# One softmax head of four turned by TensorE in the larger tiles; two value banks and a spread output projection in the small tiles

### What is the reference?

```python
# layer 0 attention, x: (1, 1024, 256), G=4, QPG=4, D=128
q = (x @ wq + bq).reshape(b, t, G, QPG, D).transpose(0, 2, 3, 1, 4)
kv = (x @ wkv + bkv).reshape(b, t, G, 1, 2 * D).transpose(0, 2, 3, 1, 4)
k, v = (kv[..., :D], kv[..., D:])
q = q + pe
k = k + pe
scores = jnp.einsum('bgqtd,bgksd->bgqts', q, k) / math.sqrt(D)
scores = jnp.where(causal, scores, -jnp.inf)
probs = jax.nn.softmax(scores, axis=-1)
out = jnp.einsum('bgqts,bgksd->btgqd', probs, v).reshape(b, t, G * QPG * D)
return out @ wo
```

### Which lines change?

In the larger tiles the last head of each group of four (u % 4 == 3) is normalised by GpSimd and turned by TensorE in two halves, one step apart, both through the first bank of psT; the transposing DMA takes the other three. In the small tiles the odd value groups up to G = 13 go to the second bank of psS, so a group waits for the emptying of the one two before it. The output projection of the first three tiles moves to the fourth bank of psS, one head a step from step 12 on and four in the last, instead of four heads in each of steps 21 to 24.

```diff
+        def by_pe(u):
+            return u < UT or u % QPG == QPG - 1
         def chunks(i):
-            return [(c, min(4, i + 1 - c)) for c in range(0, i + 1, 4)]
+            k = min(4, i + 1) if i < TURN else -(-(i + 1) // 2)
+            return [(c, min(k, i + 1 - c)) for c in range(0, i + 1, k)]
         def pv_bank(G):
+            if G % 2 and G <= GT - 3:
+                return psS[:, 1, :]
             return psT[:, 1, :] if G > GT and G % 2 else psO[:, :]
+        NSPREAD = TURN - 1
+        def wo_bank(i):
+            return psS[:, 3, 0:E] if i < NSPREAD else psM[:, 0:E]
+        def pv_before(G):
+            if G % 2:
+                return G - 2 if G <= GT - 3 or G > GT + 1 else G - 1 if G < GT else -1
+            return G - 1 if G == GT else G - 2
...
+            if by_pe(u):
+                for m, (c, k) in enumerate(chunks(unit(u)[0])):
+                    turn_at.setdefault(u + LAG + m - (1 if u >= UT else 0), []).append((u, c, k, n_))
+                    n_ += 1
+        def turn_bank(u, n_):
+            return psT[:, 0 if u >= UT else n_ % 2, :]
...
# SyncE: only units that are not by_pe are turned by DMA
+                if not by_pe(u):
+                    sp.wait_ge(p_hi, dma_units[u])
+                    sp.wait_ge(p_lo, dma_units[u])
...
# GpSimd
-                if u < UT:
+                if by_pe(u):
                     pool.wait_ge(rinv_ready, u + 1)
...
# TensorE
+                for u, c, k, n_ in turn_at.get(st_, []):
+                    pe.wait_ge(normed, pe_units[u])
+                    if n_ >= 2:
+                        pe.wait_ge(pT_lo, n_ if n_ > chunk_end[UT - 1] else n_ - 1)
+                    for b in range(k):
+                        ins = te.transpose(turn_bank(u, n_)[:, b * P:(b + 1) * P],
+                                           probs[:, u % 4, (c + b) * P:(c + b + 1) * P], ident[:, :])
+                    ins.then_inc(pT_ps, 1)
...
-                        if G >= 1:
-                            pe.wait_ge(oT_lo, G if G <= GT else G - 1)
+                        if pv_before(G) >= 0:
+                            pe.wait_ge(oT_lo, pv_before(G) + 1)
...
+                i, part = tile_at(st_, 12, HQ - QPG + 1)
+                if i is not None and i < NSPREAD:
+                    if part % QPG == 0:
+                        pe.wait_ge(oT_lo, NG * i + part // QPG + 1)
...
+                    for h in range(part, HQ if part == HQ - QPG else part + 1):
+                        ins = three(wo_bank(i), oT[:, 0, h, :], oT[:, 1, h, :], wo_hl[:, 0, h, :], wo_hl[:, 1, h, :],
+                                    h == 0, h == HQ - 1)
```

More of the change, by code:

```diff
@@ L52, in build_program @@
     GT = TURN * NG
-    NTURN = 4
+    NTURN = QPG - 1
     with ExitStack() as ctx:
@@ L128, in build_program @@
         h_hl = slot(0, 1).bitcast(BF16).rearrange("p (w k n) -> p w k n", w=2, k=KE)
-        p_hl = slot(1, 3).bitcast(BF16).rearrange("p (s j w n) -> p s j w n", s=NTURN, j=NT, w=2)
+        p_hl = slot(1, 3)[:, 0:NTURN * NT * P].bitcast(BF16).rearrange("p (s j w n) -> p s j w n", s=NTURN, j=NT, w=2)
         wgu_f = slot(6, 7).rearrange("p (k n) -> p k n", k=KE)
@@ L338, in pv_bank @@
         def pv_bank(G):
+            if G % 2 and G <= GT - 3:
+                return psS[:, 1, :]
             return psT[:, 1, :] if G > GT and G % 2 else psO[:, :]
-        chunk_end = []
-        for u in range(NU):
-            chunk_end.append((chunk_end[-1] if u else 0) + len(chunks(unit(u)[0])))
+        NSPREAD = TURN - 1
[5 more added lines that the diff above has]
+            return G - 1 if G == GT else G - 2
+        chunk_end, pe_units, dma_units = [], [], []
+        turn_at = {}
+        n_ = 0
+        for u in range(NU):
+            if by_pe(u):
+                for m, (c, k) in enumerate(chunks(unit(u)[0])):
+                    turn_at.setdefault(u + LAG + m - (1 if u >= UT else 0), []).append((u, c, k, n_))
+                    n_ += 1
+            chunk_end.append(n_)
+            pe_units.append((pe_units[-1] if u else 0) + (1 if by_pe(u) else 0))
+            dma_units.append(u + 1 - pe_units[-1])
+        def turn_bank(u, n_):
+            return psT[:, 0 if u >= UT else n_ % 2, :]
         proj = [("k", g, n) for n in (0,) for g in range(NG)] + [("v", i, 0) for i in range(NT // 2)]
@@ L446, in _ @@
                 G = u // QPG
[L447 to L452, removed]
+                if not by_pe(u):
+                    sp.wait_ge(p_hi, dma_units[u])
+                    sp.wait_ge(p_lo, dma_units[u])
+                    sp.wait_ge(pv, G - 1)
+                    sp.dma_start_transpose(
+                        pT[:, G % 2, 0:i + 1, :, h % QPG, :].rearrange("p j w n -> p (j w) n"),
+                        p_hl[:, h % QPG, 0:i + 1, :, :].rearrange("p j w n -> p (j w n)")).then_inc(turned[h % QPG], 16)
                 if u == 7 * HQ - 2:
@@ L711, in weights_high @@
                     s.activation(wdn[:, 0, 1:3, :], wdn_f[:, 1:3, :], ACT.Copy).then_inc(w_hi, 1)
-            nh = [0]
             def attention(st_):
@@ L723, in attention @@
                                  pv_bank(G).rearrange("p (h n) -> p h n", h=QPG), ACT.Copy).then_inc(oT_hi, 1)
-                if LAG <= st_ < UT + LAG:
-                    u = st_ - LAG
+                for u, c, k, n_ in turn_at.get(st_, []):
                     i, h = unit(u)
@@ L729, in attention @@
                         act.wait_ge(pv, G - 1)
[L730 to L735, removed]
+                    act.wait_ge(pT_ps, n_ + 1)
+                    s.activation(pT[:, G % 2, c:c + k, 0, h % QPG, :],
+                                 turn_bank(u, n_)[:, 0:k * P].rearrange("p (k n) -> p k n", k=k),
+                                 ACT.Copy).then_inc(pT_hi, 1)
                 if st_ < NU:
@@ L740, in attention @@
                     act.wait_ge(negmax_ready, u + 1)
-                    if u >= UT + 4:
-                        act.wait_ge(p_lo, u - UT - 3)
+                    if u >= 4 and by_pe(u - 4):
+                        act.wait_ge(pT_ps, chunk_end[u - 4])
                     elif u >= 4:
-                        act.wait_ge(pT_ps, chunk_end[u - 4])
+                        act.wait_ge(p_lo, dma_units[u - 4])
                     s.activation(probs[:, u % 4, 0:w], psS[:, 2 * (u % 2):2 * (u % 2) + 2, :]
@@ L748, in attention @@
                         .then_inc(exp_done, 1)
-                if UT + 1 <= st_ <= NU:
+                if UT + 1 <= st_ <= NU and not by_pe(st_ - 1):
                     u = st_ - 1
@@ L752, in attention @@
                     act.wait_ge(rinv_ready, u + 1)
-                    if u >= UT + NTURN:
-                        act.wait_ge(turned[u % NTURN], 16 * ((u - UT) // NTURN))
-                    s.activation(p_hl[:, u % NTURN, 0:i + 1, 0, :],
+                    if u >= UT + QPG:
+                        act.wait_ge(turned[h % QPG], 16 * ((u - UT) // QPG))
+                    s.activation(p_hl[:, h % QPG, 0:i + 1, 0, :],
                                  probs[:, u % 4, 0:(i + 1) * P].rearrange("p (j n) -> p j n", n=P), ACT.Copy,
@@ L1081, in weights_low @@
                     v.tensor_tensor(wdn[:, 1, 1:3, :], wdn_f[:, 1:3, :], wdn[:, 0, 1:3, :], ALU.subtract).then_inc(w_lo, 1)
-            nl = [0]
             mx8, neg, zsum, top4, den, rr = (small[:, 20:28], small[:, 28:29], small[:, 29:30],
@@ L1092, in attention @@
                     dve.wait_ge(exp_done, u + 1)
-                    if u >= UT + 4:
-                        dve.wait_ge(p_hi, u - UT - 3)
+                    if u >= 4 and by_pe(u - 4):
+                        dve.wait_ge(normed, pe_units[u - 4])
                     elif u >= 4:
-                        dve.wait_ge(normed, u - 3)
+                        dve.wait_ge(p_hi, dma_units[u - 4])
                     v.reciprocal(rinv[:, u % 4:u % 4 + 1], rowsum[:, u % 4:u % 4 + 1]).then_inc(rinv_ready, 1)
@@ L1111, in attention @@
                         .then_inc(negmax_ready, 1)
-                if UT + 2 <= st_ <= NU + 1:
+                if UT + 2 <= st_ <= NU + 1 and not by_pe(st_ - 2):
                     u = st_ - 2
                     i, h = unit(u)
[L1115 to L1118, removed]
+                    dve.wait_ge(p_hi, dma_units[u])
+                    if u >= UT + QPG:
+                        dve.wait_ge(turned[h % QPG], 16 * ((u - UT) // QPG))
+                    v.scalar_tensor_tensor(out=p_hl[:, h % QPG, 0:i + 1, 1, :],
                                            in0=probs[:, u % 4, 0:(i + 1) * P].rearrange("p (j n) -> p j n", n=P),
-                                           scalar=rinv[:, u % 4:u % 4 + 1], in1=p_hl[:, u % NTURN, 0:i + 1, 0, :],
+                                           scalar=rinv[:, u % 4:u % 4 + 1], in1=p_hl[:, h % QPG, 0:i + 1, 0, :],
                                            op0=ALU.mult, op1=ALU.subtract).then_inc(p_lo, 1)
-                if LAG <= st_ < UT + LAG:
-                    u = st_ - LAG
```

(40 more changed lines are left out.)

### What does the profiler show before the change?

The page is one execution under the profiler, slowest core; times in us unless marked ns, Lnnn a source line. Parts: engine busy times, 40 slices in busy tenths (PEclk is TensorE's granted clock), DMA queues, the critical chain, the costliest instruction groups (busy, mean ns, idle before and its releaser), DMA issues.

```text
span 767.9 us, 12032 instructions
## 1 busy us (share of the span) xinstructions
PE 593.4 (77%) x4296; PEld 374.8 (49%) x4296; DVE 521.1 (68%) x1169; ACT 373.5 (49%) x775; POOL 170.9 (22%) x176
## 2 busy tenths in 40 slices
PE   2857996769797887978977867997974545679997
PEld 1322443546464543634433424785743344457775
DVE  6766775676767887888887774455886534646665
ACT  2443435555656776677576572144344120364442
POOL 3044765323343000000000000233443010242000
PEclk8799997999899998999999997999987655679999
DMA  8400100000001475787888866540056770000000
GB/s 323 163 1 0 31 29 7 1 2 1 2 1 47 88 120 99 136 153 119 161 170 165 144 116 155 146 207 1 2 126 176 146 96 10 0 1 8 8 16 27
DMA packets 173274, 61.50 MB, mean 80 GB/s; under 512 B 161264, under 2 KB 168736, under 8 KB 172448
## 3 DMA queue, kind: packets, MB, share of 16 engines
q1 hardware_dynamic: 164768, 60.22, 34.9%
q10 hardware_dynamic: 8448, 0.53, 0.8%
HBM read 29.27 MB, written 4.19 MB: 44 GB/s over the span
## 4 chain that ended last, share of the span: by engine, by line
PE 38%; DVE 29%; ACT 13%; issue 9%; SPq 5%; DMA 3%; POOL 3%; ACTq 0%; DVEq 0%; POOLq 0%
PE psS L1441 18%; PE psO L1441 7%; PE psM L1441 7%; DVE negmax L1109 6%; ACT wq_region L745 3%; ACT q_region L755 3%; SPq L502 2%; DVE q_region L1118 2%; PE psT L1441 2%; POOL q_region L563 2%; SPq L491 2%; PE psT L1553 2%; PE psT L1837 1%; ACT wkv_region L722 1%; DVE wkv_region L1102 1%
## 5 line engine op out<-in xcount | busy, mean ns | idle before, releaser
L1441 PE MATMUL psS<-k_region,q_region 128*128 128x512 bf16 (+5 forms) x896 | 173.2, 329 | 39.0 <-ACT wq_region L745 22.7
L1441 PEld LDWEIGHTS psS<-k_region,q_region 128*128 128x128 bf16 x896 | 85.9, 103 | 108.3 <-ACT wq_region L745 30.8
L745 ACT ACTIVATE wq_region<-psS,negmax 128x128 f32<-128x128 f32 (+7 forms) x128 | 94.8, 741 | 89.8 <-DVE negmax L1109 88.9
L1109 DVE TENSOR_REDUCE negmax<-psS 128x1 f32<-128x128 f32 (+7 forms) x128 | 95.4, 745 | 21.2 <-PE psS L1441 21.0
L1441 PE MATMUL psO<-pt_region,v_region 128*128 128x512 bf16 x276 | 80.1, 403 | 18.2 <-DVE wkv_region L1102 18.2
L1118 DVE SCALAR_TENSOR_TENSOR q_region<-wq_region,rinv,q_region 128x640 bf16<-128x640 f32 (+3 forms) x64 | 68.9, 1076 | 0.9 <-ACT q_region L755 0.9
L1441 PE MATMUL psS<-q_region 128*128 128x256 bf16 (+1 forms) x672 | 62.4, 247 | 3.7 <-DMA q_region<-packed_heads 3.7
L755 ACT ACTIVATE q_region<-wq_region,rinv 128x640 bf16<-128x640 f32 (+3 forms) x64 | 62.5, 978 | 0.0
L578 POOL TENSOR_TENSOR wq_region<-wq_region,rinv 128x128 f32<-128x128 f32 (+3 forms) x64 | 46.0, 719 | 69.3 <-DVE rinv L1097 69.3
L570 POOL TENSOR_TENSOR rstd<-ve,mhalf 128x1 f32<-128x1 f32 x16 | 10.7, 671 | 218.5 <-DVE ve L1054 218.5
L1441 PEld LDWEIGHTS psS<-q_region 128*128 128x128 bf16 x672 | 52.9, 100 | 10.8 <-DMA q_region<-packed_heads 3.9
(11 more groups left out here) (229 smaller groups left out, 1063.3 us busy)
## 6 DMA issues: line engine op xcount, KB each, us to landing
q_region<-in_zeros SPq DMA_DIRECT2D x2, 2048.0 KB, 8.4
pt_region<-in_zeros SPq DMA_DIRECT2D x2, 2048.0 KB, 10.2
q_region<-in_wq SPq DMA_DIRECT2D x1, 2048.0 KB, 12.8
pt_region<-in_wo SPq DMA_DIRECT2D x4, 512.0 KB, 10.6
k_region<-in_w SPq DMA_DIRECT2D x2, 792.0 KB, 5.8
pt_region<-in_wmod SPq DMA_DIRECT2D x1, 1536.0 KB, 16.2
packed_heads<-wq_region SPq DMA_DIRECT2D x2, 768.0 KB, 3.8
q_region<-packed_heads SPq DMA_DIRECT2D x48, 32.0 KB, 2.6
```

The lines of the kernel that those rows point to most:

```text
L745: s.activation(probs[:, u % 4, 0:w], psS[:, 2 * (u % 2):2 * (u % 2) + 2, :] .rearrange("p a n -> p (a n)")[:, 0:w], ACT.Exp, bias=negmax[: ...
L1109: v.tensor_reduce(negmax[:, u % 4:u % 4 + 1], psS[:, 2 * (u % 2):2 * (u % 2) + 2, :] .rearrange("p a n -> p (a n)")[:, 0:w], AX.X, ALU.max ...
L1441: return te.matmul(out_, lhsT=lhsT, rhs=rhs, start=start, stop=stop)
```

### How long did it take before?

| what | before |
|---|---|
| median of three runs | 769.82 us (769.49 to 770.81) |
| the profiled execution | 769.94 us, span 767.9 us |
| TensorE matmuls busy | 593.4 us (77%) |
| VectorE busy | 521.1 us (68%) |
| ScalarE busy | 373.5 us (49%) |
| GpSimd busy | 170.9 us (22%) |
| small tiles of the attention | about 126 to 258 us of the span |
| larger tiles | about 258 to 468 us |

### What happened to the run time?

Change in run time: -1.7%.

The changed kernel takes 756.12 us (median of 4 runs, 754.79 to 759.72) against 769.65 us, a ratio of 0.983 (95% interval 0.981 to 0.985): faster by 13.5 us. Its profiled execution took 756.16 us, with a span of 754.4 us.

What follows compares the result with a forecast made beforehand. The prediction took TensorE's wait for the one value bank to bound the small tiles, with VectorE and ScalarE close behind: 769.8 - 11 (small tiles) + 4 (larger tiles) = 762.8 us, predicted as 763 us, range 752 to 775 us.

Steps and rivals of the forecast that it cites:

- its term for the small tiles: Small tiles: half of up to 22.6 us of TensorE's waits for the value bank goes, a gain of 11 us.
- its term for the larger tiles: Larger tiles: the new chain through GpSimd, TensorE, ScalarE and VectorE costs 0.25 us for each of 16 units, 4 us.
- The single bank binds, and a second one frees a group from it: Small tiles: TensorE waits 18.2 and 4.4 us for the one value bank; a second can free up to 22.6 us.
- The spread projection moves the same matmuls and only evens out the steps: Small tiles: spreading the output projection leaves its matmuls the same; no gain was counted for it.
- Half of the 22.6 us of waits, 11 us, for the second bank: Small tiles: of 22.6 us of waits that the second value bank could remove, 11 us were counted as gained.
- VectorE, which alternates with ScalarE, was thought to bind close behind: Small tiles, fourth tile: VectorE busy 31.37 of 43 us against TensorE's 36.60, so the next limit lies close behind.
- A loss of 4 us in the larger tiles: Larger tiles: nothing that binds is taken away, and the new chain adds 0.25 us for each of 16 units.
- no wait for a transposing DMA had shown: Larger tiles: no wait for a transposing DMA shows, though its engines are busy 0.88 of the seventh tile.
- a new chain through GpSimd: Larger tiles: turned heads go through GpSimd, TensorE, ScalarE and VectorE with one bank, including the last head of all.
- the 18 us estimated from the small tiles' transposes: Larger tiles: TensorE gains 104 transposes at 0.175 us each, 18 us of work, most falling into its idle time.
- the quarter of a microsecond counted for each of 16 units: Larger tiles: the new chain's cost that reaches the end, 0.25 us for each of 16 units, 4 us.

### Why the prediction had the right direction and half the size

**The main cause.** The 13.5 us come from the small tiles: with their two parts alone, and the heads of the larger tiles turned by DMA as before, the kernel took 755.6 us against 769.7 us, 14.1 us less. Two things held each other there. TensorE waited for the single value bank, 18.2 us in all, and for four steps of each tile the bunched output projection made it the limit. Alone, the second bank brought 4.7 us and the spread projection 5.5 us; with the other in place each is worth about 9 us (from 764.2 us with one bank and the spread, and from 764.6 us with two banks and the bunched projection in its new bank, to 755.6 us). The forecast was 763 us, a gain of 7 us: its term for the small tiles was 3 us short and its term for the larger tiles 4 us too high, and both errors point the same way.

**The single bank binds, and a second one frees a group from it: right.** The wait fell from 18.2 to 2.0 us. The Trainium skill, page "Perfetto Trace Analysis", section "Matmuls", says that independent groups of matmuls should rotate through PSUM banks so that emptying one overlaps the next group; by that rule the wait should go, and the trace agrees. With the second bank alone, however, most of the idle time came back as other waits: in the second to fourth tiles TensorE then waited 7.4 us for exponentials, where it had waited 0.4 us.

**"The spread projection moves the same matmuls and only evens out the steps", so nothing was counted for it: wrong.** This step failed. The evening out is worth as much as the bank: alone it took the kernel to 764.2 us. A step with twelve projection matmuls took 2.4 to 2.7 us in the third tile, and with three 1.4 to 1.6 us. With the second bank alone TensorE waited for nothing between the first and the last projection matmul of a tile, and 7.4 us for exponentials outside; spread out, the matmuls fall into those waits, of which 1.4 us were left with both parts. In this kernel all engines follow one step list and the scores run only two units ahead, so the cost of a full step is not made up later; that is our reading of it. With two banks and the projection bunched as before, but in its new PSUM bank, the kernel took 764.6 us, no better than with the second bank alone (765.0 us); so the levelling is what counts and not the place.

**Half of the 22.6 us of waits, 11 us, for the second bank: too small for the small tiles, and near by luck.** The small tiles gave 14.1 us, but the second bank alone, to which the 11 us were credited, gave 4.7 us; the rest came with the step that was put at nothing. With both parts TensorE's idle time in the second to fourth tiles fell by 9.8 us (19.3 to 9.5 us), about the half that was counted, and its busy time by 5.4 us, which had not been counted. Half was taken because VectorE, which alternates with ScalarE, was thought to bind close behind; with both parts in, VectorE is busy 74.6 and TensorE 84.3 of 93.7 us in the second to fourth tiles. With 15 of the 16 heads' products then left out of the projection of the first three tiles, some 15 us of TensorE work, the kernel took 750.3 us: about 10 us of that work had been hidden. So the next limit is near, as forecast: TensorE is still the busier engine, but of the work taken from it only a third reached the end.

In that stretch of the second to fourth tiles the two parts took off 7.0 and 5.3 us alone and 15.3 us together. This is more than the sum, though the stretch differed by 1.5 us between the kernel before and the kernel with the larger tiles' half alone (108.98 and 110.48 us), whose code is the same there, and the intervals of the whole times don't exclude a plain sum.

**A part of it is TensorE's clock.** The prediction left it out. The granted clock of the second to fourth tiles was 0.94 before, 0.97 with the spread alone, and 1.00 with both parts or with the second bank alone. Before, after an idle time of 2.61 us the next three score matmuls took 1.16 us, and the three that began 2.4 us later 0.65 us, the lower and the higher of 1.2 and 2.4 GHz. Not every such wait brings it down: with the spread alone, two value matmuls behind a wait of the same 2.61 us took 0.60 us, where before they took 1.01 us. TensorE's busy time fell from 89.7 to 84.3 us; about 1.3 us of it is projection work that moved ahead of the stretch (twelve matmuls, which hold TensorE for 1.31 us in the third tile), so an estimate of 4 us is the clock's. The Trainium skill, page "TensorE: Matmul & The Clock Gate", section "A second HAM failure mode: psum-queue depth-cycling", describes a kernel in which short idle times between groups that cycle through PSUM banks made the clock fall and rise; here the groups waited for one bank, and with a second the granted clock of the stretch went from 0.94 to 1.00.

**A loss of 4 us in the larger tiles: wrong in size.** Turning one head of four on TensorE, alone, made no difference (769.8 against 769.7 us, ratio 0.9988 to 1.0016). The steps behind it held in part: no wait for a transposing DMA had shown, and a new chain through GpSimd appeared. The 104 transposes were busy for 18.4 us, as the 18 us estimated from the small tiles' transposes had it, but this overlaps their neighbours' time: TensorE's busy time rose by 8.2 us. The step that failed is the price of the chain. TensorE had been waiting 21.2 us for exponentials there; it now waits 1.7 us for them and 17.3 us ahead of the transposes. One wait replaced the other, and the quarter of a microsecond counted for each of 16 units did not reach the end. That GpSimd's normalisation would slow VectorE by some 8 us (below) was not foreseen; it did not reach the end either.

**What stays open.** Behind the last maximum the changed kernel takes 2.4 us more, and the kernel with the small-tile half alone 2.5 us more, while that with the larger tiles' half alone takes 0.8 us less (768.5 - 457.25 against 767.9 - 455.85). Among the kernel before and the five kernels that turn all heads of the larger tiles by DMA, which do the same work there, the stretch runs from 311.6 to 314.6 us, so these differences may be scatter of single executions; no run settles it. How the 14.1 us divide between idle time and the clock is an estimate.

### What carries over to other kernels?

When engines follow one step list in order, look at the load of each step and not only at the wait. Here a second buffer paid in full only once the work between its uses was level, and a bunch of matmuls that "only moves" was worth as much as the wait itself. Alone, each of the two parts looked like little more than a third of the gain, so try such parts together before dropping one. Work moved to an engine that had been waiting cost nothing here, as its new waits fitted into the old ones, but taking it off a DMA queue that nobody waited for gained nothing either.

### What did the runs show of the hardware that was not expected?

GpSimd's normalisation slows VectorE in the larger tiles. VectorE's and GpSimd's timelines of the kernel after, in the eighth tile:

```profile
422.05 1.28 DVE L1144 SCALAR_TENSOR_TENSOR q_region<-wq_region,rinv,q_region 128x1024 bf16<-128x1024 f32 x1
...
426.12 2.44 DVE L1144 SCALAR_TENSOR_TENSOR q_region<-wq_region,rinv,q_region 128x1024 bf16<-128x1024 f32 x1
```

```profile
425.59 1.89 POOL L611 TENSOR_TENSOR wq_region<-wq_region,rinv 128x1024 f32<-128x1024 f32 x1
```

The same instruction takes 1.28 us by itself and 2.44 us when it starts inside GpSimd's 1.89 us; it ends 1.08 us after GpSimd, so little of it was done before. Of the 48 such instructions of this kernel 12 are more than 0.05 us longer than the rest of their shape, and each of the 12 overlaps one of GpSimd's normalisations, by 0.6 to 1.4 us; each is longer by about that overlap less 0.2 us. Three more overlap by at most 0.22 us and are at most 0.03 us longer. The longest of these 64 instructions took 1.285 us in the kernel before, where GpSimd normalised no head of the larger tiles. The 48 that are left after take 60.1 us instead of the 51.7 us of 48 at the old mean of 1.076 us. That is 8.4 us of VectorE time, and it more than covers VectorE's 6.3 us more in the larger tiles, since there one instruction was traded for two of about half its length. The Trainium skill, page "SBUF — State Buffer", section "Who interferes with whom", says that a VectorE instruction with two SBUF inputs contends with a GpSimd instruction that reads SBUF; this instruction has two such inputs, and the trace agrees.
